# A feature-interaction kernel on one core: first tile contracted in float32, ten one-hot fields in the later tiles

**Profiler page.** How to read it: one execution, slowest core, us unless ns; L and a number is a source line. 1 busy time by engine, 2 the same in 40 slices (tenths; PEclk the granted TensorE clock), 3 DMA queues, 4 the chain that set the end, 5 groups by cost and what they waited for, 6 DMA issues and landing times.

```text
span 266.1 us, 3576 instructions
## 1 busy us (share of the span) xinstructions
PE 224.0 (84%) x1195; PEld 188.1 (71%) x1195; DVE 187.9 (71%) x222; ACT 170.1 (64%) x255; POOL 140.3 (53%) x129
## 2 busy tenths in 40 slices
PE   0966793987749889999759999993999999989996
PEld 0943582776527768899648788982878997869994
DVE  1299977969957898996478899872977988731300
ACT  3544689596645879844186998332869845997322
POOL 4777877878787777878777888781000000000000
PEclk9995797595988999999979999998699999999999
DMA  6517523450433344122324400324230223100000
GB/s 183 147 18 210 150 41 112 76 169 16 116 46 43 52 52 66 17 78 61 49 52 48 72 6 7 110 45 62 49 32 0 48 52 71 40 13 0 2 0 0
DMA packets 52740, 16.03 MB, mean 60 GB/s; under 512 B 47209, under 2 KB 50745, under 8 KB 52722
## 3 DMA queue, kind: packets, MB, share of 16 engines
q1 hardware_dynamic: 48722, 14.78, 24.9%
q0 software_dynamic: 4000, 1.03, 3.6%
HBM read 11.89 MB, written 3.90 MB: 59 GB/s over the span
## 4 chain that ended last, share of the span: by engine, by line
PE 37%; SPq 18%; DMA 13%; POOL 9%; ACT 9%; issue 9%; DVE 4%; ACTq 0%; DVEq 0%
SPq L409 16%; POOL rows_sb L484 9%; PE gz_ps L572 8%; DMA rows_dram<-rows_sb 6%; PE xt_ps L540 3%; PE xt_ps L541 3%; PE xt_ps L542 3%; ACT gram_sb L713 3%; PE sel_ps L521 3%; DMA x_f<-rows_dram 3%; DMA e_dram<-emb_split 2%; PE gz_ps L560 2%; PE xt_ps L510 2%; ACT prod_hi L713 2%; PE gz_ps L562 2%
## 5 line engine op out<-in xcount | busy, mean ns | idle before, releaser
L484 POOL DMA_INDIRECT rows_sb<-tables_dram,index_sb x125 | 140.1, 1121 | 40.7 <-issue 37.8
L894 DVE TENSOR_TENSOR prod_lo<-prod,prod_hi 128x1024 fp32r<-128x1024 f32 x48 | 58.6, 1220 | 10.4 <-ACT prod_hi L713 10.0
L713 ACT ACTIVATE prod_hi<-prod 128x1024 fp32r<-128x1024 f32 x64 | 60.4, 944 | 2.4 <-DVE prod L933 2.2
L933 DVE TENSOR_TENSOR prod<-sel_ps,base_sb 128x1024 f32<-128x1024 f32 x48 | 58.3, 1217 | 2.1 <-PE sel_ps L521 1.4
L713 ACT ACTIVATE gram_sb<-gz_ps 128x320 f32<-128x320 f32 x64 | 42.8, 760 | 6.4 <-PE gz_ps L562 5.6
L540 PE MATMUL xt_ps<-prod_hi,w_hi 128*128 128x512 f32 x96 | 41.5, 432 | 2.0 <-DVE prod_lo L894 1.3
L541 PE MATMUL xt_ps<-prod_lo,w_hi 128*128 128x512 f32 x96 | 40.4, 420 | 0.0
L542 PE MATMUL xt_ps<-prod_hi,w_lo 128*128 128x512 f32 x96 | 40.2, 419 | 0.0
L572 PEld LDWEIGHTS gz_ps<-gram_sb,w_sb 128*128 128x128 f32 x312 | 37.1, 192 | 1.7 <-ACT gram_sb L713 0.6
L572 PE MATMUL gz_ps<-gram_sb,w_sb 128*128 128x128 f32 x312 | 37.5, 275 | 0.0
L521 PE MATMUL sel_ps<-embT,sel_r 103*128 103x512 f32 x96 | 35.4, 455 | 0.5 <-DVE prod L933 0.5
(11 more groups left out here) (114 smaller groups left out, 293.2 us busy)
## 6 DMA issues: line engine op xcount, KB each, us to landing
e_diag<-e_dram SPq DMA_DIRECT2D x128, 20.0 KB, 1.7
w_sb<-w_dram SPq DMA_DIRECT2D x3, 832.0 KB
rows_sb<-tables_dram,index_sb POOLq DMA_INDIRECT x125, 2.4
e_dram<-emb_split SPq DMA_DIRECT2D x3, 640.0 KB, 3.2
wt_sb<-wt_dram SPq DMA_DIRECT2D x2, 512.0 KB
rows_dram<-rows_sb SPq DMA_DIRECT2D x13, 64.0 KB, 2.2
e_dram<-emb_split SPq DMA_DIRECT2D x2, 320.0 KB, 3.2
gram_sb<-tables_a_dram SPq DMA_DIRECT2D x1, 512.0 KB, 3.6
```

The costliest lines, as they stand in the source:

```text
L484: pool.indirect_dma_start(rows_sb[:, i, :], None, tables, bass.IndirectOffsetOnAxis(ap=index_sb[:, i:i + 1], axis=0),).then_inc(looked_up[ ...
L713: return nc.scalar.activation(o, i, ACT.Copy)
L894: return nc.vector.tensor_tensor(o, whole, hi, ALU.subtract)
L933: nc.vector.tensor_tensor(prod[:, s, :, :], sel_ps[s % 2][:, :, :], base, ALU.mult).then_inc(mult_done, 1)
```

**Old kernel.**

- median of 3 runs: 270.8 us
- the profiled execution: time, span: 267.86 us, 266.1 us
- TensorE matmul busy: 224.0 us (84%), 1195 instructions
- VectorE busy: 187.9 us (71%), 222 instructions
- ScalarE busy: 170.1 us (64%), 255 instructions
- GpSimd busy: 140.3 us, 125 gathers, in the first 3/4 of the span
- granted clock, mean of the span: 0.923
- granted clock, 27.2 to 75.6 us: 0.79 (TensorE busy 36.36 of 48.40 us, VectorE 40.33)
- granted clock, 75.6 to 126 us: 0.97 (TensorE busy 46.07 of 50.40 us, VectorE 42.64)
- SyncE queue, line 409, on the chain of waits: 16% of the span

**Computes.**

```python
e = jnp.stack([tbl_0[ids[:, 0]], ..., tbl_38[ids[:, 38]]], axis=1)        # B, 39, 16
x, outs = e, []
for W in (W0, W1):                                                        # (128, 39*39), (128, 128*39)
    inter = (x[:, :, None, :] * e[:, None, :, :]).reshape(B, x.shape[1] * 39, 16)
    x = jnp.einsum('bid,hi->bhd', inter, W)
    outs.append(x.sum(axis=-1))
h = jnp.concatenate([*outs, dense_ctx], axis=1)                           # 128 + 128 + 16
h = jnp.maximum(h @ W_top1 + b_top1, 0.0)
h = jnp.maximum(h @ W_top2 + b_top2, 0.0)
y = h @ W_top3
```

**Patch.** In tile 0 (steps 0 to 15) `main` contracts `prod` with the unsplit W0 in float32, with no high and low part; the splitting of W0 moves from before step 0 to steps 7 and 9. Tiles 1 to 3 take ten fields by one-hot instead of eight, so there are 119 gathers instead of 125; the 37 pieces are worked in five batches (7, 8, 8, 8, 6) instead of four. Column 3 comes from SBUF as columns 0 to 2 do. In the SyncE queue column 4 is brought before `store_emb(0)`. The splits of the embeddings, the zeroing of `e_diag` and the Gram steps stand at other steps.

```diff
-NS = 8
+NS = 10
-WIDE = [NL + 1] + [NL] * (TILES - 1)
+WIDE = [32] + [NL] * (TILES - 1)
-DIRECT = BUFS
+DIRECT = COLS
+WHOLE = COLS * STEPS
+FIRST_BATCH, BATCH = F - WIDE[0], 8
+BATCHES = [PIECES[0:FIRST_BATCH]] + [PIECES[i:i + BATCH] for i in range(FIRST_BATCH, len(PIECES), BATCH)]
-G_START = [14, 14, 14, 12]
+G_START = [17, 16, 15, 12]
-SPLITS = {10: (0, 0, P), 26: (1, 0, P), 42: (2, 0, P), 54: (3, 0, P // 2), 58: (3, P // 2, P)}
-HOT_AT = {2: 2, 6: 3}
+SPLITS = {12: (0, 0, P), 26: (1, 0, P), 41: (2, 0, P), 51: (3, 0, P // 2), 57: (3, P // 2, P)}
+HOT_AT = {2: 2, 5: 3, 8: 4}
...
 # SyncE
             store_small(0)
             load_small(0)
-            store_small(1)
+            load_small(1)
+            load_small(2)
             store_rows(0)
...
-            store_small(2)
-            bring(3)
+            store_small(1)
+            store_rows(3)
             load_emb(0, 0, P)
...
             for t in range(TILES - 1):
                 k = COLS * (t + 1)
-                if t > 0:
-                    bring(k)
+                bring(k)
                 store_emb(t, 0, P)
-                if t == 0:
-                    bring(k)
                 diagonals(t, 0)
...
 # TensorE
                 if n == 0:
+                    pe.wait_ge(w0_sum, 1)
+                if n == WHOLE:
                     pe.wait_ge(w0_ready, 1)
...
+                if n < WHOLE:
+                    pe.wait_ge(mult_done, n + 1)
+                    if s < LAST:
+                        for a in range(2):
+                            i = 2 * s + a
+                            mm = nc.tensor.matmul(x1_ps, w0_sb[:, i * H:(i + 1) * H], prod[:, s, a, :],
+                                                  start=(i == 0), stop=False)
+                    else:
+                        mm = nc.tensor.matmul(x1_ps, w0_sb[0:32, CHUNKS * H:(CHUNKS + 1) * H], prod[0:32, s, 0, :],
+                                              start=False, stop=True)
...
-            keep_busy(3, 512)
+            keep_busy(6, 512)
...
-                if n + 3 < END:
+                if n < WHOLE and s > 0:
+                    main(n)
                     partners(n + 3)
-                main(n)
+                else:
+                    if n + 3 < END:
+                        partners(n + 3)
+                    main(n)
...
 # ScalarE
-            act.wait_ge(w0_sum, 1)
-            copy(w0_hi[:, :, :].rearrange("p k h -> p (k h)"), w0a_sb).then_inc(w0_hi_done, 1)
...
-                if n + 1 < END:
+                if WHOLE <= n + 1 < END:
                     products_hi(n + 1)
...
-                if n in (3, 5, 7, 9):
-                    zero_diag((n - 3) // 2)
-                if n == 4:
+                if n in (3, 6, 9, 10):
+                    zero_diag((3, 6, 9, 10).index(n))
+                if n == 7:
+                    w0_high()
+                if n == 11:
                     dense_high()
...
 # VectorE
+            dve.wait_ge(w0_in, 2 * 16)
+            nc.vector.tensor_tensor(w0_sb, w0a_sb, w0b_sb, ALU.add).then_inc(w0_sum, 1)
+            masks()
             pick(0, gz_pair)
...
-            products_lo(0)
...
-                if n + 1 < END:
+                if WHOLE <= n + 1 < END:
                     products_lo(n + 1)
...
+                if n == 9:
+                    w0_low()
+                if n == 12:
                     dense_low()
```

More of the change, by code:

```diff
@@ L138, in rows_at, with pieces_of, small_ready, x_loads @@
     return sum(WIDE[0:t]) * P * D
-SPLITS = {10: (0, 0, P), 26: (1, 0, P), 42: (2, 0, P), 54: (3, 0, P // 2), 58: (3, P // 2, P)}
-HOT_AT = {2: 2, 6: 3}
+SPLITS = {12: (0, 0, P), 26: (1, 0, P), 41: (2, 0, P), 51: (3, 0, P // 2), 57: (3, P // 2, P)}
+HOT_AT = {2: 2, 5: 3, 8: 4}
+def pieces_of(t):
+    return PIECES.index((t, WIDE[t] - NL)) * D, (PIECES.index((t, NS - 1)) + 1) * D
+def small_ready(t):
+    return [i + 1 for i, batch in enumerate(BATCHES) if batch[0][0] <= t][-1]
+def x_loads(k):
+    return len([q for q in range(DIRECT, k + 1) if q % BUFS == k % BUFS])
 def splits_done(t, p):
@@ L201, in build @@
         emb_rows = sb("emb_rows", [P, WIDE[0] * D])
-        emb_small = sb("emb_small", [P, TILES, NS * D])
+        emb_small = sb("emb_small", [P, len(PIECES) * D])
         emb_split = sb("emb_split", [P, D, 2 * GF])
@@ L235, in build @@
         small_a = gram_flat[:, 0:NS * WA]
-        picked = gram_flat[:, NS * WA:2 * NS * WA]
-        mask_sb = gram_flat[:, 2 * NS * WA:2 * NS * WA + len(PIECES) * SPAN_A].rearrange("p (f a) -> p f a", a=SPAN_A)
+        picked = gram_flat[:, NS * WA:NS * WA + BATCH * WA]
+        at = NS * WA + BATCH * WA
+        mask_sb = gram_flat[:, at:at + len(PIECES) * SPAN_A].rearrange("p (f a) -> p f a", a=SPAN_A)
+        at = at + len(PIECES) * SPAN_A
+        w0_sb = gram_flat[:, at:at + (CHUNKS + 1) * H]
         x1T_hi_flat = x1T_hi[:, :, :, :].rearrange("p c n h -> p (c n h)")
         x1T_lo_flat = x1T_lo[:, :, :, :].rearrange("p c n h -> p (c n h)")
-        keys_r, pick_r = x1T_hi_flat[0:NS, 0:512], x1T_lo_flat[0:NS, 0:NS]
         prod_lo_flat = prod_lo[:, :, :, :].rearrange("p s a n -> p (s a n)")
-        hot = [prod_lo_flat[0:KEYS_A, 0:NS * P], prod_lo_flat[0:KEYS_A, NS * P:2 * NS * P],
-               x1T_hi_flat[0:KEYS_A, 2 * 512:], x1T_hi_flat[0:KEYS_A, 2 * 512:]]
-        apart = x1T_lo_flat[0:KEYS_A, 2 * 512:]
+        prod_hi_flat = prod_hi[:, :, :, :].rearrange("p s a n -> p (s a n)")
+        hot = [prod_lo_flat[0:KEYS_A, i % 3 * BATCH * P:(i % 3 + 1) * BATCH * P] for i in range(len(BATCHES))]
+        apart = prod_hi_flat[0:KEYS_A, 0:BATCH * P]
+        keys_r, pick_r = prod_hi_flat[0:NS, BATCH * P:BATCH * P + B], prod_hi_flat[0:NS, BATCH * P + B:BATCH * P + B + NS]
         w0a_sb = prod[:, 0, :, :].rearrange("p a n -> p (a n)")[:, 0:(CHUNKS + 1) * H]
@@ L285, in build @@
         consts_in = sem("consts_in")
+        w0_in = sem("w0_in")
+        small_ids_in = sem("small_ids_in")
         dense_in = sem("dense_in")
@@ L355, in store_small @@
             def store_small(t):
[L356 to L359, removed]
+                first, end = pieces_of(t)
+                sp.wait_ge(small_done, small_ready(t))
+                sp.dma_start(small_dram[t * P:(t + 1) * P, WIDE[t] - NL:, :],
+                             emb_small[:, first:end].rearrange("p (f d) -> p f d", d=D)).then_inc(small_stored[t], 16)
             def store_rows(k):
@@ L423, in _ @@
             sp.dma_start(small_a, tables_a).then_inc(small_a_in, 16)
-            sp.dma_start(small_ids_sb[:, :], small_ids).then_inc(keys_in, 16)
-            sp.dma_start(w0a_sb, w0a).then_inc(consts_in, 16)
-            sp.dma_start(w0b_sb, w0b).then_inc(consts_in, 16)
+            sp.dma_start(w0a_sb, w0a).then_inc(w0_in, 16)
+            sp.dma_start(w0b_sb, w0b).then_inc(w0_in, 16)
+            sp.dma_start(small_ids_sb[:, :], small_ids).then_inc(small_ids_in, 16)
             sp.dma_start(sel_sb, sel).then_inc(consts_in, 16)
@@ L430, in _ @@
             load_small(0)
-            store_small(1)
+            load_small(1)
+            load_small(2)
             store_rows(0)
-            load_small(1)
+            load_w1(0)
+            load_small(3)
             sp.dma_start(dense3_sb, dense3).then_inc(dense_in, 16)
             sp.dma_start(wt1d3_sb, wt1d3).then_inc(dense_in, 16)
-            load_small(2)
-            load_w1(0)
             store_rows(1)
@@ L449, in _ @@
             sp.dma_start(b2_sb[:, :], b2).then_inc(tower_in, 16)
+            store_small(2)
             store_small(3)
@@ L534, in main @@
                     pe.wait_ge(x1_taken, k)
[L535 to L542, removed]
-                else:
-                    mm = nc.tensor.matmul(x1_ps, w0_hi[0:LROWS, CHUNKS, :], prod_hi[0:LROWS, s, 0, :],
-                                          start=False, stop=True)
+                if n < WHOLE:
[8 more added lines that the diff above has]
+                                              start=False, stop=True)
+                else:
+                    pe.wait_ge(lo_done, n - WHOLE + 1)
+                    if s < LAST:
+                        for a in range(2):
+                            i = 2 * s + a
+                            hi, lo = prod_hi[:, s, a, :], prod_lo[:, s, a, :]
+                            nc.tensor.matmul(x1_ps, w0_hi[:, i, :], hi, start=(i == 0), stop=False)
+                            nc.tensor.matmul(x1_ps, w0_hi[:, i, :], lo, start=False, stop=False)
+                            mm = nc.tensor.matmul(x1_ps, w0_lo[:, i, :], hi, start=False, stop=False)
+                    else:
+                        mm = nc.tensor.matmul(x1_ps, w0_hi[0:LROWS, CHUNKS, :], prod_hi[0:LROWS, s, 0, :],
+                                              start=False, stop=True)
                 mm.then_inc(main_done, 1)
@@ L614, in spread @@
                     pe.wait_ge(pick_ready, 1)
-                    pe.wait_ge(keys_ready, 3)
+                    pe.wait_ge(keys_ready, 2)
```

(95 more changed lines are left out.)

**Estimate beforehand.** The gather was taken to pace tile 0, TensorE and the SyncE queue's order later tiles. Up to 9.6 us gained at column 4's base rows, less 2 us and 2 us, left about 6 us: 265 us, range 258 to 272.

**After the run.** Run time went up by 1.3%.

The changed kernel took 273.91 us (median of 4 runs, 272.61 to 275.3) against 271.37 us of the kernel before in the same runs: a ratio of 1.0134, with a 95% interval of 1.008 to 1.0187. Timed once more together with the last experiment it took 276.59 us against 270.55 us, 1.0186 (1.0053 to 1.0319). So it is slower: the two measurements put it at 1.3 and 1.9%, and both intervals leave out 1. Repeats of one kernel spread over some 3 to 6 us, so the ratios leave the slower repeats of either kernel out, while the medians are over all repeats.

The account below looks back on a forecast made before the run.

Parts of the forecast that it names:

- Column 4 leaves near 60 us: Tile 0: column 4, ahead of the embeddings' store, leaves near 60 not 70.0 us; base rows near 68 instead of 77.6.
- the shift should last to the end: Tiles after tile 0: held by TensorE and SyncE queue order, not the gather, so up to 9.6 us gained should last.
- The gather paces tile 0: Tile 0: gathers at about 1.3 us each set the pace; column 3 lands near 48 us, column 4 near 59.
- TensorE needs 8 us a column: Tile 0: products, last chunk, partners and transposes estimated at 8 us a column at full clock, 16 at half.
- near 53: Tile 0: column 3, now taken from SBUF, can start near 53 us instead of 61.55.
- VectorE is relieved of twelve subtractions: Tile 0: twelve subtractions of 1.22 us leave VectorE, the busiest engine there, 3.7 us for each column.
- 2 us taken off for six more pieces and the fifth batch: One-hot work: six more pieces and a fifth batch take 2 us off the gain.
- 2 us for the later Gram steps: Gram work moved from steps 14 to 16 to later ones, and waits for first diagonals, take 2 us off the gain.
- Half clock in all of tile 0: Tile 0: TensorE at 16 us a column from 26 us starts tile 1 near 88, 10 us later; slower by over 1%: 0.13.

Follow-up runs that it names:

- the last experiment: The changed kernel with the one-hot stores of tiles 2 and 3 behind column 4 and tile 0's embeddings split at step 10: 265.82 us, ratio 0.9821.

**Why the prediction was wrong.**

It forecast 265 us, 6 us less than before, and gave 0.13 to what happened, a kernel slower by over 1%.

The measured cause is the order of the transfers in the SyncE queue, each of which waits in turn. The change adds a fifth one-hot batch, and the store that waits for that batch stands before column 4, which does not need it. Column 4's data in turn stand before the split of tile 0's embeddings in the programs of ScalarE and VectorE; the embeddings' sixteen diagonal transfers stand before column 5, the second column of tile 1. Its base rows, which its first multiplication waits for, came at 93.65 us instead of 89.75, after TensorE had been idle for 7.5 us. With the two one-hot stores put behind column 4, the split moved back from step 12 to step 10 and all the added work kept, the kernel took 265.82 us against 276.59 us of the changed kernel on the same chip. Not all of this is the order: in the profiles of these two, column 5 lies 9.3 us apart, of which 7.1 us come after the last one-hot sum, and the other 2.2 us before it, where the slower one had the lower clock. With the stores moved alone the kernel took 270.66 us, with the split moved alone 268.75 us; both are at or under the kernel before (270.73 us beside them).

- **Column 4 leaves near 60 us and its base rows come near 68, up to 9.6 us gained.** This step failed: its wait was missed. I looked at what had been moved out of column 4's way, the store of the embeddings, and not at what was now in front of it. Its gathers had landed by 55.3 us (with the one-hot stores behind it, it left then), but in the changed kernel it left at 67.16 us and its base rows came at 74.12 us: 3.5 us gained instead of 9.6. Waits for one-hot sums were the largest group among the queue's own waits between 40 and 110 us (us in total, times, longest):

```profile
SPq L381 <- DVE emb_small L1070: 25.0, 3, 10.4
```

- **Later tiles are held by TensorE and the order of the queue, so the shift should last to the end.** The second failing step, and the one that turned the sign. A gain at column 4 does not carry over to column 5: with the embeddings' split moved from step 10 to step 12 it stood behind column 4's data, the embeddings left at 75.58 us instead of 69.63, and column 5 came 3.9 us later than before. What was right is that a shift at column 5 lasts to the end: from there on all eight profiles took 176 to 178 us.
- **The gather paces tile 0, and TensorE needs 8 us a column.** Wrong. Column 3's last gather began at 42.6 us, but its base rows were selected at 59.12 us, not near 53. The windows of the changed kernel's first profile (us, then TensorE, weight load, VectorE, ScalarE and GpSimd busy, granted clock, DMA share, GB/s) show TensorE busy for 83% and then 95% of the time:

```profile
27.90:43.70 15.80, 13.18 (x47) 7.13 (x47) 7.59 (x14) 7.74 (x11) 11.96 (x13) 0.89 0.37 98
43.70:65.80 22.10, 21.06 (x86) 12.76 (x87) 14.79 (x20) 15.94 (x19) 16.79 (x18) 0.92 0.32 77
65.80:93.60 27.80, 15.30 (x37) 7.19 (x37) 14.53 (x17) 9.35 (x14) 21.40 (x22) 0.81 0.36 60
```

  I had left the one-hot searches out of the 8 us (about 1.1 us to spread and 1.9 us to find eight fields, and 2.4 us on VectorE before the next product). Columns 1 and 2 took 16.8 and 14.4 us from base rows to base rows; column 3 took 15.0, of which 4.0 were the wait for column 4's data. With the one-hot stores out of the way column 3 still took 11.1 us, TensorE idle for 0.5 of them, so column 4's base rows came at 70.05 us and not near 68. The third window is the chain: 15.3 us busy in 27.8.
- **VectorE is relieved of twelve subtractions, at 0.84 us of TensorE for a float32 product instead of 0.72 us for three float32r ones.** Right in its numbers. The subtractions went from 48 to 36, and float32 records start 0.43 us apart, two to a product. With the three split matmuls put back the kernel took 279.41 us, so the float32 products did not cost the time; what they gained was not settled, for the clock differed too (0.74 against 0.91).
- **2 us taken off for six more pieces and the fifth batch, 2 us for the later Gram steps.** By the 3.0 us of TensorE for eight fields I estimate 2.3 us for six, about what was taken off; the dear part of the batch was its place in the queue, which was put at nothing. After column 5, where the later Gram steps act, the changed kernel needed 1.2 us more. With eight fields again, all else changed, column 5 came at 87.48 us and the kernel took 268.68 us.
- **Half clock in all of tile 0 as the strongest way to a slower kernel, about 280 us.** (Four columns of 16 us from 26 us on end at 90 us, not at 88 as the prediction has it.) It was not the cause in the first profile: the granted clock was about 0.9 from 27.9 to 65.8 us, against 0.77 in the kernel before. The variant with both order edits had 0.83 there and was faster all the same. A low clock does add to the time in some executions: in the changed kernel's second profile it was 0.53 for 20 us, and the last one-hot sum came 4.4 us later.

That the kernel with both order edits took 265.82 us, near the forecast of 265, is luck in part: its column 4 came at 74.40 us, 3.2 us and not 9.6 us before that of the kernel before, and nothing shows the rest of the sum.

**What to carry to other kernels.**

When a change adds a producer, look in every in-order queue for what stands behind the wait on it, not only for what the change moved out of the way; an independent transfer behind such a wait is held for as long as the wait lasts (here column 4, ready at 55.3 us, left at 67.16). Follow a gain over at least one more hand-over before letting it last to the end: here column 4 came 3.5 us earlier and column 5 3.9 us later. A point after which every variant needs the same time, here column 5's base rows with 176 to 178 us to go, turns a question about the kernel into one about a single timestamp.

**What the runs showed of the hardware.**

Issuing adds up when it is serial. In the changed kernel sixteen diagonal transfers of 20 KB took the SyncE queue from 79.6 to 87.0 us, 0.47 us each, while one landed 1.8 us (median) after its issue. The Trainium skill, DMA: Bandwidth & Descriptors, section "Issuing engines are not separate DMA queues", says that starting DMAs from several engines saves only the sequencer's time, usually small beside the transfer; for a single transfer this trace agrees (0.47 us against 1.8), but for sixteen in a row the time was 7.4 us, all of it on the chain of waits.

The granted clock of the same program in the same stretch differed between executions: from 28.9 to 49.4 us it was 0.53 in the second profile of the changed kernel and 0.85 in the first. After the idle 7.5 us before column 5 the first matmuls ran at the lower of the two levels, 1.2 GHz:

```profile
95.07 0.63 PE L574 MATMUL xt_ps<-prod_hi,w_hi 128*128 128x512 f32 x1
95.49 0.63 PE L575 MATMUL xt_ps<-prod_lo,w_hi 128*128 128x512 f32 x1
...
100.52 0.39 PE L574 MATMUL xt_ps<-prod_hi,w_hi 128*128 128x512 f32 x1
100.75 0.40 PE L575 MATMUL xt_ps<-prod_lo,w_hi 128*128 128x512 f32 x1
```

Starts are 0.42 us apart at first and 0.23 us five microseconds later. The Trainium skill, TensorE: Matmul & The Clock Gate, Part 1, says that a clock gate lets pulses through according to how busy the array has lately been; the stretch after the idle 7.5 us agrees in kind. The second profile does not fit so simple a reading: TensorE was busy for 20.46 of the 20.50 us from 28.9 us on and was still granted only 0.53, and no run here shows why.
